# Two attentions of a Flamingo block on one core: score banks five and three, and a new order of work on four engines

## The chip, the cores and the metric

The kernel runs on one core of a Trainium2 chip. The metric is the device time of one execution in microseconds, the median of several runs; shorter is better. The profile shows one execution, in which every time is counted from the first instruction of the program.

## What is computed

Everything is in float32. Batch 64, 128 tokens, 128 channels; a context of 77 tokens with 64 channels for each batch entry.

```python
def _mha(x, y, ...):                      # 16 heads of 32
    xn = _ln(x, lnx_g, lnx_b); yn = _ln(y, lny_g, lny_b)
    q, k, v = xn @ wq, yn @ wk, yn @ wv   # per head
    a = softmax(q @ k.T * D ** -0.5)
    if causal:
        a = a * mask                      # after the softmax
    x_out = x + (a @ v) @ li1_w + li1_b
    h = gelu(_ln(x_out, ln3_g, ln3_b) @ li2_w + li2_b)
    return x_out + h @ li3_w + li3_b

x1 = _ln(_layernorm(x), ln1_g, ln1_b)
x1 = x1 + _mha(x1, x1, a1_..., causal=True)      # first attention and its MLP
x1 = _ln(x1, ln2_g, ln2_b)
x1 = x1 + _mha(x1, ctx_512, a2_..., causal=False) # second attention and its MLP
x = x + tanh(g_xattn) * x1
x = x + tanh(g_ffn) * moe(_layernorm(x))          # 8 experts, the best 2 of each token
```

## The kernel before

The program runs its stages one after the other: weights, first attention (`a1`), its MLP, second attention (`a2`), its MLP with the gate, then the expert stage. The change touches only the function `attention`, which is called once for each attention, with `self_attn` true in the first. There are no loops on the chip in it: each engine has its instructions written out in the order of the Python code, and takes them strictly in that order; semaphores hold an instruction back until its data are there and its buffer is free. That written order is all that sets the order of the work.

The 64 batch entries are taken in 16 groups of 4 (`g`), the 16 heads in 4 lots of 4 (`c`). One pair (g, c) is a **period**, number n = 4g + c; each engine has a function `period(g, c)`. In a period the attention of lot n is worked out, and on the side a quarter of the projections of the next group: lot c of q and k, and batch entry c of v (in the second attention v and k come two at a time, v in even and k in odd periods). The steps, with the engine that does each and the names used below:

- **scores(n)** (TensorE, line 413): 16 products of q and k, four banks of PSUM `ps_s`, one for each head j of the lot. **max j** (DVE, 688): row maxima, from PSUM. **exp j** (ScalarE, 570): four activations, one for each batch entry, each with its row sum.
- **t j** (TensorE, 422): four transposes of the exponentials of head j into a bank. DVE takes it to SBUF (697, with the mask in the first attention; 701 in the second).
- **rd** (TensorE, 431): transposes of the reciprocals of the row sums. Ahead of it are `reciprocals` (DVE, 708) and `widen` (POOL, 889); ScalarE takes the bank behind it (`take_rden`, 578).
- **o** (TensorE, 446): values times transposed exponentials; DVE multiplies by the reciprocals (`normalise`, 716).
- **l** (TensorE, 455): one quarter of the output projection of the group before; DVE adds the residual (723).
- **q, k, v** (TensorE, 383, 388 or 397, 368 or 376): the projections for group g+1; ScalarE takes q (544) and k (550 or 560), DVE takes v (682).
- **z** and in the second attention **y** (TensorE, 352 and 360), in periods with c = 0: transposes of the normalised inputs of group g+1, taken by ScalarE (534, 540).
- The norms of group g+2: `first_stats`, `first_aggr`, `second_stats`, `second_aggr` on DVE (628 to 668), `first_power`, `first_norm`, `affine`, `second_power`, `second_norm`, `residuals` on POOL (819 to 868).

PSUM has eight banks. Four (`SB`) hold scores: head j of lot n lies in bank (4n + j) mod SB, and `scores(n)` waits for the exponential that frees the last of its banks. The other `NB = 8 - SB` banks are a **ring** for all other products of TensorE: each product takes the next bank in turn, and waits until the product NB places ahead of it has been taken out by ScalarE or DVE:

```python
def score_bank(n, j):
    return ps_s[(n * HPC + j) % SB]
...
if n > 0:
    pe.wait_ge(exped, (n + 1) * HPC - SB)
...
if len(taken) >= NB:
    signal, count = emptied(*taken[-NB])
    pe.wait_ge(signal, count)
```

With SB = 4, `scores(n + 1)`, which TensorE meets at the end of period n, waits for exp 3 of lot n. With SB = 5 the same line makes it wait for exp 2.

Of the kernel before, what the change touches and what calls it, by code (L numbers as in the profile page):

```python
# [25 lines left out]
G = BATCH // BG  # L26
# [183 lines left out]
def attention(nc, d, w, name):  # L210

    self_attn = name == "a1"
# [1 line left out]
    cy = C if self_attn else CTX_C  # L214
    aw = w.attn[name]

    SB = 4
    NB = 8 - SB
    halves = not self_attn
    with ExitStack() as ctx:  # L220
# [124 lines left out]
        def _(pe):  # L345

            def turn_z(g):

                pe.wait_ge(z_done, g + 1)
                bank = take(pe, "z", g)  # L350
                for b in range(BG):
                    last = nc.tensor.transpose(bank[:, bcols(b)], z[:, b, :], w.ident[:, :])
                last.then_inc(z_mm, 1)
# [71 lines left out]
            def turn_rden(n):  # L425

                pe.wait_ge(widened, n + 1)
                bank = take(pe, "rd", n)
                for b in range(BG):
                    wide = rden_wide[:, b, :, :].rearrange("p h d -> p (h d)")  # L430
                    last = nc.tensor.transpose(bank[:, bcols(b)], wide, w.ident[:, :])
                last.then_inc(rden_turned, 1)
# [26 lines left out]
            def project_late(g, c):  # L459
                if c == 0 and g >= 2:  # L460
                    project_out(g - 2, BG - 1)
                elif c > 0 and g >= 1:
                    project_out(g - 1, c - 1)

            def period(g, c):

                n = g * HC + c
                late = n > 0
                ahead = g + 1 < G
                if late:  # L470
                    turn(n - 1, 3)
                    turn_rden(n - 1)
                if c == 0 and ahead:
                    turn_z(g + 1)
                    if not self_attn:
                        turn_y(g + 1)
                project_late(g, c)
                if late:
                    values(n - 1)
                turn(n, 0)  # L480
                if ahead:
                    make_v(g + 1, c)
                turn(n, 1)
                if ahead:
                    make_q(g + 1, c)
                turn(n, 2)
                if ahead:
                    make_k(g + 1, c)
                if n + 1 < G * HC:
                    scores(n + 1)  # L490

            turn_z(0)
            if not self_attn:
# [22 lines left out]
            n = G * HC  # L516
# [9 lines left out]
        def _(act):  # L526
# [53 lines left out]
            def period(g, c):  # L580
                n = g * HC + c
                ahead = g + 1 < G
                exps(n, 0)
                if n > 0:
                    take_rden(n - 1)
                if c == 0 and ahead:
                    take_z(g + 1)
                    if not self_attn:
                        take_y(g + 1)
                exps(n, 1)  # L590
                exps(n, 2)
                exps(n, 3)
                if ahead:
                    take_q(g + 1, c)
                    take_k(g + 1, c)
# [24 lines left out]
        def _(dve):  # L620
# [113 lines left out]
            def period(g, c):  # L734
                n = g * HC + c
                ahead = g + 2 < G
                if n > 0:
                    reciprocals(n - 1)
                maxima(n, 0)
                if ahead and c == 0:  # L740
                    first_stats(g + 2)
                if n > 0:
                    take_turned(n - 1, 3)
                maxima(n, 1)
                maxima(n, 2)
                maxima(n, 3)
                residual_late(g, c)
                if ahead and c == 0:
                    first_aggr(g + 2)
                if n > 0:  # L750
                    normalise(n - 1)
                if ahead and c == 3:
                    second_aggr(g + 2)
                take_turned(n, 0)
                if g + 1 < G:
                    take_v(g + 1, c)
                if ahead and c == 2:
                    second_stats(g + 2)
                take_turned(n, 1)
                take_turned(n, 2)  # L760

            first_stats(0)
            first_aggr(0)
# [38 lines left out]
            n = G * HC  # L802
# [12 lines left out]
        def _(pool):  # L815
# [93 lines left out]
            for g in range(G):  # L909
                for c in range(HC):  # L910
                    if g * HC + c > 0:
                        widen(g * HC + c - 1)
                    if g + 2 >= G:
                        continue
                    if c == 0:
                        first_power(g + 2)
                        first_norm(g + 2)
                    elif c == 1 and self_attn:
                        affine(g + 2)
                    elif c == 2:  # L920
                        residuals(g + 2)
                    elif c == 3:
                        second_power(g + 2)
                        second_norm(g + 2)
            widen(G * HC - 1)
            pool.wait_ge(res_done, G)
            if self_attn:
# [896 lines left out]
```

## Time and profile before

| | us |
|---|---|
| median of three runs | 1916.87 (1915.6 to 1917.48) |
| the profiled execution, its time | 1913.81 |
| its span, first to last instruction | 1912.1 |
| first exponential to the last period's first in the first attention | 67.82 to 603.37 |
| the same in the second attention | 789.02 to 1284.09 |

The profiled execution is thus 1.7 us longer than its span, and 3.1 us under the median of the runs. Over the whole span TensorE is busy 86%, DVE 71%, ScalarE 67% and POOL 43%, but the stages differ: the two attentions are the two stretches where TensorE, DVE and ScalarE all work at once, the MLPs lie between, and the last quarter belongs to the experts. In a row of the timeline stand the start, the length, the engine, line, operation, the tiles written and read with their shapes, how many instructions of a kind were merged, and in brackets how long the engine had been idle before, and what ended that. A float32 matmul shows as two rows on TensorE, so `x8` for l are four products.

### The profile page before, as it was taken

How to read it: one execution, taken by the hardware profiler on the slowest of the kernel's cores; microseconds unless marked ns; L12 is line 12 of the kernel's file. 1: busy time of each engine (PE TensorE's matmuls, PEld its weight loads, DVE VectorE, ACT ScalarE, POOL GpSimd, SP SyncE). 2: the span in 40 equal slices, each digit the busy share in tenths (PEclk: the TensorE clock that was granted, in tenths of full speed). 3: DMA queues.
4: the chain of work that ended last, by engine and by line, in shares of the span. 5: the costliest groups of instructions: out<-in, count | busy, mean ns of one | idle time of the engine just before them, and what ended most of it. 6: DMA issues, size and time to landing. Idle time of an engine off the chain costs nothing. (4 is left out here: it accounts for less than half of the span.)

```text
span 1912.1 us, 51530 instructions
## 1 busy us (share of the span) xinstructions
PE 1643.1 (86%) x17208; PEld 1272.0 (67%) x17208; DVE 1350.1 (71%) x3716; ACT 1271.8 (67%) x5607; POOL 820.4 (43%) x908
## 2 busy tenths in 40 slices
PE   3899999999997897799999999987996079999970
PEld 2466666666666666477777777765774079999970
DVE  2688888888886676688888888875776346676651
ACT  0688888888885442588888888883552056666650
POOL 3454444544420466442424242302331577774625
PEclk9999999999999899899999999998997589999995
DMA  4000000005200000000000000004110133434332
GB/s 94 12 7 13 7 13 7 8 13 168 61 2 2 1 1 1 8 6 4 5 4 6 4 6 4 2 2 122 28 29 11 36 104 119 115 115 120 104 86 81
DMA packets 111410, 73.25 MB, mean 38 GB/s; under 512 B 18272, under 2 KB 104288, under 8 KB 111200
## 3 DMA queue, kind: packets, MB, share of 16 engines
q1 hardware_dynamic: 97552, 46.92, 8.6%
q0 software_dynamic: 9952, 22.04, 4.0%
q8 instruction: 120, 1.97, 0.4%
q10 hardware_dynamic: 3696, 1.58, 0.4%
q14 instruction: 90, 0.74, 0.1%
HBM read 36.94 MB, written 33.55 MB: 37 GB/s over the span
## 5 line engine op out<-in xcount | busy, mean ns | idle before, releaser
L570 ACT ACTIVATE a_e<-a_ps_s,a_nmax 128x128 f32<-128x128 f32 (+1 forms) x2048 | 678.7, 392 | 122.9 <-DVE a_nmax L688 105.2
L570 ACT ACTIVATION_READ_ACCUMULATOR a_e<-a_ps_s,a_nmax 128x1 f32 x2048 | 518.8, 254 | 0.0
L422 PEld LDWEIGHTS a_ring<-ident,a_e 128*128 128x128 f32 (+1 forms) x2048 | 225.8, 144 | 195.4 <-ACT a_e L570 131.2
L688 DVE TENSOR_REDUCE a_nmax<-a_ps_s 128x4 f32<-128x512 f32 (+1 forms) x512 | 273.1, 574 | 111.0 <-PE a_ps_s L413 111.0
L422 PE MATMUL a_ring<-ident,a_e 128*128 128x128 f32 (+1 forms) x2048 | 327.8, 285 | 16.8 <-ACT a_e L570 16.3
L889 POOL COPY a_rden_wide<-a_rden 128x512 f32<-128x512 f32 x128 | 78.1, 610 | 434.1 <-DVE a_rden L708 434.1
L1645 ACT ACTIVATE moe_h<-moe_ps_h,moe_w 128x128 f32<-128x128 f32 x640 | 182.5, 368 | 100.4 <-PE moe_ps_h L1599 100.4
L697 DVE TENSOR_TENSOR a_eT<-a_ring,later 128x512 f32<-128x512 f32 x256 | 173.9, 684 | 22.5 <-PE a_ring L422 21.4
L701 DVE COPY a_eT<-a_ring 77x512 f32<-77x512 f32 x256 | 169.6, 680 | 18.3 <-PE a_ring L422 13.9
L1599 PE MATMUL moe_ps_h<-moe_xT,moe_w 128*128 128x128 f32 x1280 | 171.4, 278 | 5.6 <-ACT moe_xT L1635 5.6
L413 PEld LDWEIGHTS a_ps_s<-a_k,a_q 32*128 32x128 f32 x4096 | 128.3, 187 | 65.8 <-issue 53.9
L1522 POOL DMA_INDIRECT moe_back<-y_slots,slot x128 | 126.3, 987 | 105.2 <-DVE xr L1705 63.3
L1611 PE MATMUL moe_ps_y<-moe_w,moe_h 128*128 128x128 f32 x1280 | 169.4, 276 | 0.3 <-ACT moe_h L1645 0.3
L1599 PEld LDWEIGHTS moe_ps_h<-moe_xT,moe_w 128*128 128x128 f32 x1280 | 157.2, 194 | 6.9 <-ACT moe_xT L1635 6.9
L1508 POOL DMA_INDIRECT x_slots<-xo,slot x128 | 127.4, 995 | 73.5 <-issue 38.5
L1611 PEld LDWEIGHTS moe_ps_y<-moe_w,moe_h 128*128 128x128 f32 x1280 | 156.1, 192 | 0.5 <-ACT moe_h L1645 0.5
L413 PE MATMUL a_ps_s<-a_k,a_q 32*128 32x128 f32 (+1 forms) x4096 | 148.4, 281 | 7.3 <-ACT a_e L570 5.0
L446 PE MATMUL a_ring<-a_eT,a_v 128*32 128x128 f32 (+1 forms) x4096 | 138.3, 276 | 2.3 <-DVE a_eT L697 1.3
L455 PE MATMUL a_ring<-a_li,a_oT 128*128 128x128 f32 x1024 | 135.9, 277 | 1.8 <-DVE a_oT L716 1.8
L383 PE MATMUL a_ring<-a_zT,a_wq 128*128 128x512 f32 x256 | 134.1, 607 | 0.7 <-ACT a_zT L534 0.7
L1674 DVE COPY moe_w<-w 128x516 f32 x160 | 70.6, 441 | 81.5 <-issue 64.3
L455 PEld LDWEIGHTS a_ring<-a_li,a_oT 128*128 128x128 f32 x1024 | 124.5, 193 | 3.3 <-DVE a_oT L716 2.3
(193 smaller groups left out, 2933.8 us busy)
## 6 DMA issues: line engine op xcount, KB each, us to landing
x_slots<-zeros SPq DMA_DIRECT2D x4, 2560.0 KB, 20.6
moe_x<-x_slots SPq DMA_DIRECT2D x160, 64.0 KB
y_slots<-moe_y SPq DMA_DIRECT2D x160, 64.0 KB
a_xin<-in_x SPq DMA_DIRECT2D x16, 256.0 KB, 2.9
a2m_xin<-in_x SPq DMA_DIRECT2D x16, 256.0 KB, 2.9
out<-xr POOLq DMA_DIRECT2D x8, 512.0 KB, 4.7
w<-in_W SPq DMA_DIRECT2D x1, 2048.0 KB
w<-in_W SPq DMA_DIRECT2D x8, 256.0 KB
```

The costliest lines, as they stand in the source:

```text
L383: nc.tensor.matmul(bank[:, :], aw.wq[:, bcols(c)], zT[:, :], start=True, stop=True).then_inc(q_mm, 1)
L413: last = nc.tensor.matmul(score_bank(n, j)[:, bcols(b, keys)], q[p][rows, c, bcols(b)], k[p][rows, c, bcols(b, keys)], start=True, stop=True)
L422: last = nc.tensor.transpose(bank[0:keys, bcols(b)], e[:, j, b, :], w.ident[:, :])
L446: last = nc.tensor.matmul(bank[rows, bcols(b)], v[p][:, b, h * HEAD_D:(h + 1) * HEAD_D], eT[:, c % 2 * HPC + j, bcols(b)], start=True, sto ...
L455: last = nc.tensor.matmul(bank[:, 0:C], oT[g % 2][:, c, bcols(b)], aw.li1[:, c, :], start=(c == 0), stop=(c == HC - 1))
L570: last = nc.scalar.activation(e[:, j, b, :], score_bank(n, j)[:, bcols(b, keys)], ACT.Exp, bias=nmax[:, j, b:b + 1], accum_out=den[:, c * ...
L688: nc.vector.tensor_reduce(nmax[:, j, :], s, axis=AX.X, op=ALU.max, negate=True).then_inc(maxed, 1)
L697: nc.vector.tensor_tensor(dst.rearrange("t (b s) -> t b s", s=SEQ), bank[:, :].rearrange("t (b s) -> t b s", s=SEQ), over_batches(w.later[ ...
L701: nc.vector.tensor_copy(dst, bank[0:keys, :]).then_inc(turned_out, 1)
L1599: last = nc.tensor.matmul(ps_h[p][:, f * P:(f + 1) * P], w1[k][:, f * P:(f + 1) * P], xT[p][:, :], start=True, stop=True)
L1611: last = nc.tensor.matmul(ps_y[k][:, 0:C], h[p][:, f, :], w2[k][:, f * C:(f + 1) * C], start=(f == 0), stop=(f == FC - 1))
L1645: last = nc.scalar.activation(h[p][:, f, :], ps_h[p][:, f * P:(f + 1) * P], ACT.Relu, bias=w1[k][:, FF + f:FF + f + 1])
```

## The change

In the first attention five PSUM banks hold scores and three are left for the ring; in the second it stays four and four. The order of work is written apart for the two attentions on each engine:

- First attention, TensorE: in place of t3, rd, z, l, o now t3, l, z, rd, o; and `scores(n + 1)` stands ahead of k, not behind it. ScalarE: z ahead of rd. DVE: max 0, reciprocals, max 1, t3, l, max 2, normalise, t0, v, max 3, t1, t2; `first_stats` at the period's start, `second_stats` in c = 1 (was 2), `second_aggr` in c = 2 (was 3). POOL: `second_power` and `second_norm` in c = 2 (was 3), `residuals` in c = 3 (was 2).
- Second attention, TensorE: z and y ahead of rd (were behind). DVE: `first_stats` and `second_stats` at the start of their periods, `second_aggr` behind max 0, `first_aggr` ahead of l. POOL: `residuals` in c = 1 (was 2). ScalarE as before.

```diff
--- before.py
+++ after.py
@@ -214,7 +214,7 @@
     cy = C if self_attn else CTX_C
     aw = w.attn[name]
 
-    SB = 4
+    SB = 5 if self_attn else 4
     NB = 8 - SB
     halves = not self_attn
     with ExitStack() as ctx:
@@ -469,12 +469,19 @@
                 ahead = g + 1 < G
                 if late:
                     turn(n - 1, 3)
-                    turn_rden(n - 1)
-                if c == 0 and ahead:
-                    turn_z(g + 1)
-                    if not self_attn:
+                if self_attn:
+                    project_late(g, c)
+                    if c == 0 and ahead:
+                        turn_z(g + 1)
+                    if late:
+                        turn_rden(n - 1)
+                else:
+                    if c == 0 and ahead:
+                        turn_z(g + 1)
                         turn_y(g + 1)
-                project_late(g, c)
+                    if late:
+                        turn_rden(n - 1)
+                    project_late(g, c)
                 if late:
                     values(n - 1)
                 turn(n, 0)
@@ -484,10 +491,12 @@
                 if ahead:
                     make_q(g + 1, c)
                 turn(n, 2)
-                if ahead:
+                if ahead and not self_attn:
                     make_k(g + 1, c)
                 if n + 1 < G * HC:
                     scores(n + 1)
+                if ahead and self_attn:
+                    make_k(g + 1, c)
 
             turn_z(0)
             if not self_attn:
@@ -581,12 +590,13 @@
                 n = g * HC + c
                 ahead = g + 1 < G
                 exps(n, 0)
+                if c == 0 and ahead and self_attn:
+                    take_z(g + 1)
                 if n > 0:
                     take_rden(n - 1)
-                if c == 0 and ahead:
+                if c == 0 and ahead and not self_attn:
                     take_z(g + 1)
-                    if not self_attn:
-                        take_y(g + 1)
+                    take_y(g + 1)
                 exps(n, 1)
                 exps(n, 2)
                 exps(n, 3)
@@ -734,30 +744,54 @@
             def period(g, c):
                 n = g * HC + c
                 ahead = g + 2 < G
-                if n > 0:
-                    reciprocals(n - 1)
-                maxima(n, 0)
                 if ahead and c == 0:
                     first_stats(g + 2)
-                if n > 0:
-                    take_turned(n - 1, 3)
-                maxima(n, 1)
-                maxima(n, 2)
-                maxima(n, 3)
-                residual_late(g, c)
-                if ahead and c == 0:
-                    first_aggr(g + 2)
-                if n > 0:
-                    normalise(n - 1)
-                if ahead and c == 3:
-                    second_aggr(g + 2)
-                take_turned(n, 0)
-                if g + 1 < G:
-                    take_v(g + 1, c)
-                if ahead and c == 2:
-                    second_stats(g + 2)
-                take_turned(n, 1)
-                take_turned(n, 2)
+                if self_attn:
+                    maxima(n, 0)
+                    if n > 0:
+                        reciprocals(n - 1)
+                    maxima(n, 1)
+                    if n > 0:
+                        take_turned(n - 1, 3)
+                    residual_late(g, c)
+                    maxima(n, 2)
+                    if ahead and c == 2:
+                        second_aggr(g + 2)
+                    if ahead and c == 0:
+                        first_aggr(g + 2)
+                    if n > 0:
+                        normalise(n - 1)
+                    take_turned(n, 0)
+                    if g + 1 < G:
+                        take_v(g + 1, c)
+                    maxima(n, 3)
+                    if ahead and c == 1:
+                        second_stats(g + 2)
+                    take_turned(n, 1)
+                    take_turned(n, 2)
+                else:
+                    if ahead and c == 2:
+                        second_stats(g + 2)
+                    if n > 0:
+                        reciprocals(n - 1)
+                    maxima(n, 0)
+                    if ahead and c == 3:
+                        second_aggr(g + 2)
+                    if n > 0:
+                        take_turned(n - 1, 3)
+                    maxima(n, 1)
+                    maxima(n, 2)
+                    maxima(n, 3)
+                    if ahead and c == 0:
+                        first_aggr(g + 2)
+                    residual_late(g, c)
+                    if n > 0:
+                        normalise(n - 1)
+                    take_turned(n, 0)
+                    if g + 1 < G:
+                        take_v(g + 1, c)
+                    take_turned(n, 1)
+                    take_turned(n, 2)
 
             first_stats(0)
             first_aggr(0)
@@ -915,13 +949,13 @@
                     if c == 0:
                         first_power(g + 2)
                         first_norm(g + 2)
-                    elif c == 1 and self_attn:
+                    if c == 1 and self_attn:
                         affine(g + 2)
-                    elif c == 2:
-                        residuals(g + 2)
-                    elif c == 3:
+                    if c == (2 if self_attn else 3):
                         second_power(g + 2)
                         second_norm(g + 2)
+                    if c == (3 if self_attn else 1):
+                        residuals(g + 2)
             widen(G * HC - 1)
             pool.wait_ge(res_done, G)
             if self_attn:
```

How this moves instructions, at the three places that the prediction speaks of. The names are those of the tiles without buffer numbers (`a_ring` the ring, `a_ps_s` the score banks, `a_e` exponentials, `a_eT` transposed exponentials, `a_nmax` maxima). The line numbers are those of each file, so the same step has a higher one behind the change.

TensorE, first attention, a period with c = 1, before (scores at its start, then t3, rd, l, o, t0, v, t1, q, t2, k):

```order
L413 MATMUL a_ps_s<-a_k,a_q 128x128 x16
L422 MATMUL a_ring<-ident,a_e 128x128 x4
L431 MATMUL a_ring<-ident,a_rden_wide 128x128 x4
L455 MATMUL a_ring<-a_li,a_oT 128x128 x4
L446 MATMUL a_ring<-a_eT,a_v 32x128 x16
L422 MATMUL a_ring<-ident,a_e 128x128 x4
L368 MATMUL a_ring<-a_wv,a_zT 128x512
L422 MATMUL a_ring<-ident,a_e 128x128 x4
L383 MATMUL a_ring<-a_zT,a_wq 128x512
L422 MATMUL a_ring<-ident,a_e 128x128 x4
L388 MATMUL a_ring<-a_zT,a_wk 128x512
```

The same period on TensorE with the change:

```order
L422 MATMUL a_ring<-ident,a_e 128x128 x4
L455 MATMUL a_ring<-a_li,a_oT 128x128 x4
L431 MATMUL a_ring<-ident,a_rden_wide 128x128 x4
L446 MATMUL a_ring<-a_eT,a_v 32x128 x16
L422 MATMUL a_ring<-ident,a_e 128x128 x4
L368 MATMUL a_ring<-a_wv,a_zT 128x512
L422 MATMUL a_ring<-ident,a_e 128x128 x4
L383 MATMUL a_ring<-a_zT,a_wq 128x512
L422 MATMUL a_ring<-ident,a_e 128x128 x4
L413 MATMUL a_ps_s<-a_k,a_q 128x128 x16
L388 MATMUL a_ring<-a_zT,a_wk 128x512
```

l has come ahead of rd, and the scores, at the end of the period now, ahead of k.

DVE, first attention, a period with c = 1, before:

```order
L708 RECIPROCAL a_rden<-a_den 128x16
L688 TENSOR_REDUCE a_nmax<-a_ps_s 128x4
L697 TENSOR_TENSOR a_eT<-a_ring,later 128x512
L688 TENSOR_REDUCE a_nmax<-a_ps_s 128x4 x3
L723 TENSOR_TENSOR xo<-a_ring,xo 128x128
L716 TENSOR_TENSOR a_oT<-a_ring,a_norm 128x512
L697 TENSOR_TENSOR a_eT<-a_ring,later 128x512
L682 TENSOR_TENSOR a_v<-a_ring,a_bv 128x512
L697 TENSOR_TENSOR a_eT<-a_ring,later 128x512 x2
```

The same on DVE with the change (the aggregates of `second_aggr` come one period later, in c = 2):

```order
L698 TENSOR_REDUCE a_nmax<-a_ps_s 128x4
L718 RECIPROCAL a_rden<-a_den 128x16
L698 TENSOR_REDUCE a_nmax<-a_ps_s 128x4
L707 TENSOR_TENSOR a_eT<-a_ring,later 128x512
L733 TENSOR_TENSOR xo<-a_ring,xo 128x128
L698 TENSOR_REDUCE a_nmax<-a_ps_s 128x4
L726 TENSOR_TENSOR a_oT<-a_ring,a_norm 128x512
L707 TENSOR_TENSOR a_eT<-a_ring,later 128x512
L692 TENSOR_TENSOR a_v<-a_ring,a_bv 128x512
L698 TENSOR_REDUCE a_nmax<-a_ps_s 128x4
L665 BN_STATS a_st<-a_x 128x6 x4
L707 TENSOR_TENSOR a_eT<-a_ring,later 128x512 x2
```

The maxima, three in a row before, are now one by one between the other steps, the last of them behind v; the reciprocals stand behind the first.

TensorE, second attention, a period with c = 0, before:

```order
L422 MATMUL a_ring<-ident,a_e 77x128 x4
L431 MATMUL a_ring<-ident,a_rden_wide 128x128 x4
L352 MATMUL a_ring<-ident,a_z 128x128 x4
L360 MATMUL a_ring<-ident,a_yn 128x77 x2
L455 MATMUL a_ring<-a_li,a_oT 128x128 x4
L446 MATMUL a_ring<-a_eT,a_v 32x128 x16
```

And with the change:

```order
L422 MATMUL a_ring<-ident,a_e 77x128 x4
L352 MATMUL a_ring<-ident,a_z 128x128 x4
L360 MATMUL a_ring<-ident,a_yn 128x77 x2
L431 MATMUL a_ring<-ident,a_rden_wide 128x128 x4
L455 MATMUL a_ring<-a_li,a_oT 128x128 x4
L446 MATMUL a_ring<-a_eT,a_v 32x128 x16
```

The transposes of z and y have come ahead of rd.

## Rows read from the trace of the kernel before

**Rows 1.** Engines by window: length, busy PE, PEld, DVE, ACT, POOL, PEclk, DMA.
```profile
300.00:400.00 100.00, 98.47 (x1151) 68.44 (x1151) 83.64 (x192) 87.54 (x414) 46.84 (x54) 1.00 0.04 10
```

**Rows 2.** Timeline, ScalarE, first attention: starts of four periods, one period's steps.
```profile
202.71 0.37 ACT L570 ACTIVATE a_e<-a_ps_s,a_nmax 128x128 f32<-128x128 f32 x1 [0.94 <-DVE a_nmax L688]
...
211.97 0.37 ACT L570 ACTIVATE a_e<-a_ps_s,a_nmax 128x128 f32<-128x128 f32 x1 [1.17 <-DVE a_nmax L688]
...
220.24 0.37 ACT L570 ACTIVATE a_e<-a_ps_s,a_nmax 128x128 f32<-128x128 f32 x1 [0.94 <-DVE a_nmax L688]
...
222.10 0.39 ACT L570 ACTIVATE a_e<-a_ps_s,a_nmax 128x128 f32<-128x128 f32 x1
...
226.21 0.79 ACT L544 ACTIVATE a_q<-a_ring,a_bq 128x512 f32<-128x512 f32 x1
226.78 0.80 ACT L550 ACTIVATE a_k<-a_ring,a_bk 128x512 f32<-128x512 f32 x1
228.52 0.37 ACT L570 ACTIVATE a_e<-a_ps_s,a_nmax 128x128 f32<-128x128 f32 x1 [0.94 <-DVE a_nmax L688]
```

**Rows 3.** Timeline, TensorE, first attention: a period with c = 0, then c = 1.
```profile
203.03 0.66 PE L431 MATMUL a_ring<-ident,a_rden_wide 128*128 128x128 f32 x4 [0.51 <-POOL a_rden_wide L889]
203.53 0.60 PE L352 MATMUL a_ring<-ident,a_z 128*128 128x128 f32 x4
203.96 1.06 PE L455 MATMUL a_ring<-a_li,a_oT 128*128 128x128 f32 x8
...
209.05 1.02 PE L388 MATMUL a_ring<-a_zT,a_wk 128*128 128x512 f32 x2
...
212.03 1.06 PE L455 MATMUL a_ring<-a_li,a_oT 128*128 128x128 f32 x8
...
223.68 0.66 PE L422 MATMUL a_ring<-ident,a_e 128*128 128x128 f32 x4
224.17 1.02 PE L383 MATMUL a_ring<-a_zT,a_wq 128*128 128x512 f32 x2
...
226.56 1.17 PE L413 MATMUL a_ps_s<-a_k,a_q 32*128 32x128 f32 x32
```

**Rows 4.** Timeline, POOL, first attention, end of c = 3.
```profile
199.30 3.12 POOL L819 TENSOR_SCALAR a_z<-a_x,a_mv,a_rstd 128x128 f32<-128x128 f32 x4
```

**Rows 5.** Timeline, DVE, first attention, c = 2.
```profile
223.91 0.68 DVE L682 TENSOR_TENSOR a_v<-a_ring,a_bv 128x512 f32<-128x512 f32 x1
224.50 0.86 DVE L655 BATCH_NORM_STATS2 a_st<-a_x 128x6 f32<-128x128 f32 x4
```

**Rows 6.** Timeline, TensorE, first attention, last group.
```profile
592.22 2.09 PE L413 MATMUL a_ps_s<-a_k,a_q 32*128 32x128 f32 x32 [0.83 <-ACT a_e L570]
```

**Rows 7.** Timeline, ScalarE, second attention: starts of a group's periods, z.
```profile
913.65 0.33 ACT L570 ACTIVATE a_e<-a_ps_s,a_nmax 128x77 f32<-128x77 f32 x1 [0.41 <-DVE a_nmax L688]
...
915.35 0.61 ACT L534 ACTIVATE a_zT<-a_ring 128x512 f32<-128x512 f32 x1
...
922.41 0.33 ACT L570 ACTIVATE a_e<-a_ps_s,a_nmax 128x77 f32<-128x77 f32 x1 [1.35 <-DVE a_nmax L688]
...
937.39 0.33 ACT L570 ACTIVATE a_e<-a_ps_s,a_nmax 128x77 f32<-128x77 f32 x1 [1.36 <-PE a_ring L422]
...
945.40 0.33 ACT L570 ACTIVATE a_e<-a_ps_s,a_nmax 128x77 f32<-128x77 f32 x1 [0.41 <-DVE a_nmax L688]
```

**Rows 8.** Timeline, TensorE, second attention: a period with c = 0, one step of c = 3.
```profile
913.94 0.66 PE L431 MATMUL a_ring<-ident,a_rden_wide 128*128 128x128 f32 x4 [0.28 <-POOL a_rden_wide L889]
...
915.13 1.13 PE L455 MATMUL a_ring<-a_li,a_oT 128*128 128x128 f32 x8
916.19 1.08 PE L446 MATMUL a_ring<-a_eT,a_v 77*32 77x128 f32 x32
...
942.96 0.79 PE L397 MATMUL a_ring<-a_yT,a_wk 64*128 64x154 f32 x8 [0.33 <-DVE a_eT L701]
```

**Rows 9.** Timeline, DVE, second attention, c = 3.
```profile
941.06 0.36 DVE L665 BATCH_NORM_AGGREGATE a_mv<-a_st 77x2 f32<-77x6 f32 x4
```

## The prediction

> **What bounds the kernel now.** I read the engines by window first, to see whether one is full, and then the timeline of single periods, engine by engine, to see who waits for whom. In the steady stretch of the first attention no engine is simply full: ScalarE is busy 87.5% and DVE 83.6%, and TensorE's 98.5% is a modelled figure, while the granted clock is 1.00 [rows 1]. So the period has to be taken apart.
>
> ScalarE shows the cause. From one period's first exponential to the next are 8.28 us (220.24 to 228.52), of which ScalarE stands still 0.94 at the end, each time until DVE has the first maximum [rows 2]. The chain is: exp 0 to exp 3 with the copy for rd (5.97, from 220.24 to 226.21), then `scores(n+1)`, which starts at 226.56 because with four banks it waits for exp 3, then max 0, then exp 0 at 228.52, which is 1.96 behind the start of the scores [rows 2, 3]. The q and k copies lie inside that 1.96 and cost nothing. With c = 0 the period is 9.26 (202.71 to 211.97) [rows 2]. There TensorE stands 0.51 in front of rd, because POOL widens the reciprocals late: it is in the 3.12 us of `second_norm` until 202.42 [rows 3, 4]. From then on that period is TensorE's.
>
> That period also gives TensorE's floor. From l at 203.96 to the next l at 212.03 TensorE did each step of a plain period once, with no wait seen: 8.07. z adds 0.43 (203.53 to 203.96) [rows 3]. So TensorE alone needs 8.07, or 8.50 with c = 0. This caps the change: the 0.94 of ScalarE cannot all come back, since only 8.28 - 8.07 = 0.21 of it is not also TensorE's work.
>
> In the second attention a group has periods of 8.76 (c = 0), 7.49 and 7.49 (c = 1, 2 together 14.98, from 922.41 to 937.39), and 8.01 (c = 3) [rows 7]. With c = 0 TensorE again waits for the widened reciprocals; with c = 3 it waits 0.33 in front of k for DVE's take-out of t1, which came late as `second_aggr` was ahead of t0 on DVE [rows 8, 9].
>
> **The change, part by part.**
>
> *Five banks, scores ahead of k.* `scores(n+1)` now waits for exp 2, one exp j (4.11 / 3 = 1.37, from 222.10 to 226.21 [rows 2]) earlier. The old chain falls under TensorE's floor, so the next longest loop decides. It goes through k, which ScalarE takes ahead of exp 0 of the next period: k on TensorE 1.02 and 0.04 for the handing over, ScalarE's k 0.57 (its distance from q), exp 0 and the rd copy 1.86 (220.24 to 222.10), exp 1 1.37, exp 2 until t2 may start 1.58 (as exp 1 to t1, 222.10 to 223.68), t2 0.49 (223.68 to 224.17), scores at most 1.17: 8.10 [rows 2, 3]. So I take 8.10 for a plain period, a gain of 0.18, and not TensorE's 8.07.
>
> *Three ring banks.* Each product now waits for the third before it. With a plain period laid out from t3 at 0 (l 0.49, rd 1.47, o 1.92, t0 2.93, v 3.42, t1 4.29, q 4.77, t2 5.64, scores 6.13, k 7.22) I went through all eleven waits. Most have 0.4 us or more to spare. Tight are two. t3 waits for ScalarE's q, which is behind exp 3, which is behind max 3, now behind v on DVE: v is written 1.06 after 3.42, DVE's v 0.60 (223.91 to 224.50 [rows 5]), max 3 0.73, exp 3 1.37, q 0.79 [rows 2] and 0.05: 8.02, so 0.08 to spare. And with c = 1, k waits for t1 behind `second_stats` (0.86 [rows 5]) with about nothing to spare. I count the ring at 0 because the other loops cover it; if that cover is gone, each 0.1 costs 0.1 in each of 61 periods.
>
> *l ahead of rd, z ahead of rd, `second_norm` in c = 2.* With c = 0 the widening no longer meets `second_norm`, and l and z stand ahead of rd anyway. The period falls from 9.26 to TensorE's 8.50, or by the loop through k with z's copy in it to at most 8.58. I take 8.55: a gain of 0.71. POOL in c = 2 has about 4.2 us of `second_power` and `second_norm` and is done 0.7 ahead of the next period; its `residuals` in c = 3 are read a group later.
>
> *The sum of the first attention.* Thirteen groups (2 to 14) at 0.71 + 3 x 0.18 = 1.25 give 16.2. Groups 0 and 1 have no or few l and no late norm: 8 periods at 0.18, 1.4. In the last group there are no q, k and v; the chain exp 0 and copy 1.86, exp 1 1.37, to t2 1.58, t2 0.49, scores to exp 0 1.96 is 7.26 against 8.28 now [rows 2, 3]; with 0.1 for rd behind a later reciprocal that is 0.9 for each of three periods, 2.7. Together 20.3.
>
> *The second attention.* With z and y ahead of rd the 0.28 of waiting shown there is covered [rows 8], but o, fourth behind z in the ring, then waits for ScalarE's copy of z, which still follows exp 0 and the rd copy. That copy ends at 915.96 (915.35 + 0.61), so o can start at 916.01 in place of 916.19 [rows 7, 8]. The gain with c = 0 is thus 0.18, not 0.28. `second_aggr` behind max 0 takes the wait at k away: c = 3 comes to about c = 1's 7.49, a little less as rd is earlier, 7.45: a gain of 0.55. c = 1 gains 0.05 from `first_aggr` ahead of l, c = 2 nothing. Twelve groups (2 to 13) at 0.78, and c = 3 of group 1: 9.9. Bounds: c = 0 between 0 and 0.28, c = 3 between the 0.33 of the wait [rows 8] and 0.6, so 4 to 12.
>
> Nothing is added and no DMA moves. The sum is 30.2 off the profiled execution's 1913.8: 1883.6. The median of the runs lies 3.1 above that execution, so **1887** for a median.
>
> A rule against this change: the Trainium skill, Perfetto Trace Analysis, section Matmuls, wants independent groups of products to rotate through different PSUM banks, so that taking out one overlaps the next. By it, a ring of three in place of four should bring waits back on TensorE; the second rival says what that would cost here. What I find in the rows is that a take-out ends within some 1.4 us of its product's start, and three banks give at least that.
>
> **The rivals.**
>
> 1. *Plain periods gain nothing.* The loop through k is 8.10 only if each of its seven handings-over is as short as before. Another 0.03 at six of them makes it 8.28. For it: k is now the last product, and ScalarE must take it ahead of exp 0. Against: the parts are from rows where the same waits are seen. Then 47 plain periods (39, and the 8 of groups 0 and 1) lose 0.18, 8.5 in all: 1895.
> 2. *Slower: max 3 comes late.* DVE has max 3 behind normalise, t0 and v; exp 3, q and the bank of t3 hang on it, with 0.08 to spare. If one more DVE row the length of the statistics (0.86 [rows 5]) comes ahead of max 3, plain periods are 8.88, 0.60 over now: 47 of them are 28, c = 0 adds 1, the last group and the second attention give back 12.6: some 16 slower, 1933. It decides from a delay of about 0.6. For it: DVE's order is new there, and it is busy 83.6%. Against: laid out row by row the delay is not there, and `second_stats`, the one row of that length near it, stands behind max 3.
> 3. *TensorE's clock falls.* In the last group, where TensorE waits three times in a period, one set of scores took 2.09 in place of 1.17 [rows 6, 3], the 1.2 GHz level. At 0.92 for each of 61 periods the gain of 30 would turn into a loss of 26: 1943; 33 such periods are the break-even. Against: TensorE will wait less, not more. The Trainium skill, TensorE: Matmul & The Clock Gate, section A second HAM failure mode: psum-queue depth-cycling, tells of such falls where TensorE stands briefly between groups as it cycles through PSUM; the granted clock of 1.00 [rows 1] does not bear it out for steady periods as they are.
> 4. *The second attention gives nothing*, since another wait ends as late: 1897.
> 5. *It gives more*: the first attention comes to TensorE's floor (0.03 in 47 and 0.05 in 13 periods), the last group keeps its clock (0.92), and the second attention reaches its upper bound: 5 in all, 1882.
>
> **Numbers.** Forecast 0.60, rival 1 0.15, rival 2 0.05, rival 3 0.02, rival 4 0.08, rival 5 0.10. The predicted time is the forecast's. The range 1880 to 1898 takes in rivals 1, 4 and 5 and leaves out 2 and 3 and mixtures of 1 and 4. A measurement can tell some 0.2%, 4 us, from no change. Faster by more than that hold all but 2, 3 and small remainders: 0.91; within it 0.03; slower 0.06.
>
> **What would show it.** Starts of exp 0 in the first attention 8.10 apart, 8.55 with c = 0, and near 7.35 in the last group; ScalarE's wait ahead of exp 0 gone, in its place one of about 0.5 ahead of k and one ahead of exp 3. TensorE with next to no idle time. In the second attention 8.6, 7.45, 7.5, 7.45, with a wait ahead of o. Waits of TensorE on DVE's oT or eT in the first attention would prove the ring wrong, and half clock there rival 3.

## The result, and the profile after it

The changed kernel takes 1898.63 us (median of four runs, 1894.7 to 1899.74) against 1916.6 (1915.6 to 1917.48): a ratio of 0.9903, 95% interval 0.9886 to 0.992. It is faster by 18 us; 30 were forecast, and the time lies just above the range. A second set of runs gave 1898.13 against 1916.87, 0.9901 (0.9881 to 0.9921).

The profiled execution shows which stages gave the time. Its span is 1897.0, 15.1 less than before. The table has distances between starts of exp 0, from the timeline of ScalarE; "group 0 to 15" is from the first exp 0 of group 0 to that of group 15:

| | before | forecast | after |
|---|---|---|---|
| first attention, plain period | 8.28 | 8.10 | 8.26 to 8.27 |
| first attention, c = 0 | 9.25 | 8.55 | 8.75 |
| last group: three periods together | 25.75 | 23.0 | 22.46 |
| second attention, c = 0, 1, 2, 3 | 8.76, 7.48, 7.50, 8.01 | 8.58, 7.44, 7.49, 7.46 | 8.67, 7.43, 7.49, 7.42 |
| first attention, group 0 to 15 | 509.81 | 492.2 | 502.81 |
| second attention, group 0 to 15 | 473.03 | 463.1 | 463.84 |

The first attention up to its last group gave 7.0 where 17.6 were forecast; its last group 3.3 for 2.7; the second attention 9.2 for 9.9. These are 19.5, 10.7 short of 30.2, and the 10.7 lie in two rows: 47 plain periods gained 0.01 and not 0.18 (8.0), 13 periods with c = 0 gained 0.50 and not 0.71 (2.7). Against the 19.5 stand, in this execution, a first exponential that starts 0.9 later, 0.1 more between the attentions, and 3.3 more from the second attention's last period to the end; the change touches neither of the last two stretches.

The windows of the first attention answer to [rows 1]. Columns as there:

```profile
300.00:400.00 100.00, 100.00 (x1187) 69.67 (x1185) 87.19 (x198) 90.21 (x422) 47.22 (x54) 1.00 0.04 10
```

The clock is at its upper level as before. ScalarE is busier (90.21 for 87.54), so there is more work in each microsecond, but not much more. The timeline of ScalarE over one plain period, c = 1 into c = 2, says what it now waits for; it answers to [rows 2]:

```profile
244.15 0.69 ACT L559 ACTIVATE a_k<-a_ring,a_bk 128x512 f32<-128x512 f32 x1 [0.68 <-PE a_ring L388]
244.74 0.36 ACT L579 ACTIVATE a_e<-a_ps_s,a_nmax 128x128 f32<-128x128 f32 x1
...
246.11 0.61 ACT L587 ACTIVATE a_norm<-a_ring 128x512 f32<-128x512 f32 x1
246.58 0.39 ACT L579 ACTIVATE a_e<-a_ps_s,a_nmax 128x128 f32<-128x128 f32 x1
...
247.95 0.42 ACT L579 ACTIVATE a_e<-a_ps_s,a_nmax 128x128 f32<-128x128 f32 x1
...
249.70 0.37 ACT L579 ACTIVATE a_e<-a_ps_s,a_nmax 128x128 f32<-128x128 f32 x1 [0.19 <-DVE a_nmax L698]
...
251.08 0.70 ACT L553 ACTIVATE a_q<-a_ring,a_bq 128x512 f32<-128x512 f32 x1
252.41 0.69 ACT L559 ACTIVATE a_k<-a_ring,a_bk 128x512 f32<-128x512 f32 x1 [0.63 <-PE a_ring L388]
253.00 0.36 ACT L579 ACTIVATE a_e<-a_ps_s,a_nmax 128x128 f32<-128x128 f32 x1
```

The wait of 0.94 ahead of exp 0 is gone. In its place are 0.63 ahead of k, which TensorE (line 388) ends, and 0.19 ahead of exp 3: the two waits that the prediction named. So the loop through k is closed by waits, as forecast; but it takes 253.00 - 244.74 = 8.26. The same stretch on TensorE, and below it the weight loads that belong to it, answers to [rows 3]:

```profile
249.56 0.66 PE L422 MATMUL a_ring<-ident,a_e 128*128 128x128 f32 x4
250.15 1.17 PE L413 MATMUL a_ps_s<-a_k,a_q 32*128 32x128 f32 x32
251.25 1.12 PE L388 MATMUL a_ring<-a_zT,a_wk 128*128 128x512 f32 x2
252.21 0.60 PE L422 MATMUL a_ring<-ident,a_e 128*128 128x128 f32 x4
252.65 1.06 PE L455 MATMUL a_ring<-a_li,a_oT 128*128 128x128 f32 x8
```

```profile
249.56 0.42 PEld L422 LDWEIGHTS a_ring<-ident,a_e 128*128 128x128 f32 x4 [0.70 <-ACT a_e L579]
250.15 0.98 PEld L413 LDWEIGHTS a_ps_s<-a_k,a_q 32*128 32x128 f32 x32 [0.17 <-issue]
251.25 0.30 PEld L388 LDWEIGHTS a_ring<-a_zT,a_wk 128*128 128x128 f32 x2
...
252.54 0.97 PEld L455 LDWEIGHTS a_ring<-a_li,a_oT 128*128 128x128 f32 x8
```

The loop closes without a gap. t2 waits for exp 2 (0.70 on PEld, line 422) and starts 249.56; the scores start 0.59 behind it, k 1.10 behind the scores, ScalarE's k 1.16 behind k, exp 0 0.59 behind that. With 1.84 from exp 0 to exp 1 (246.58 - 244.74), 1.37 to exp 2 and 1.61 to t2 it is 8.26. Two terms are larger than forecast by a tenth: t2 to scores 0.59 (0.49 taken), and k 1.16 (1.06 taken). The scores took 1.10 of the 1.17 allowed, and the other four are within 0.03. TensorE's matmuls show no idle time in the window either (100.00 above), so these rows alone do not tell whether this loop or TensorE's own work bounds; the run with the scores ahead of t2, below, does. In the weight rows one sees where the tenths are: l's weights start 0.11 ahead of its matmuls, those of the scores and of the k behind them start with the matmul and not ahead.

With c = 0, rd follows z with no wait, so the widening no longer holds TensorE, as in [rows 3, 4] it did:

```profile
202.98 0.60 PE L352 MATMUL a_ring<-ident,a_z 128*128 128x128 f32 x4
203.42 0.60 PE L431 MATMUL a_ring<-ident,a_rden_wide 128*128 128x128 f32 x4
```

The period is the same loop and ScalarE's copy of z in it, 8.75. In the second attention o waits for the copy of z, as forecast; TensorE, and ScalarE's row that ends the wait (they answer to [rows 7, 8]):

```profile
904.90 1.08 PE L446 MATMUL a_ring<-a_eT,a_v 77*32 77x128 f32 x32 [0.44 <-ACT a_zT L543]
```

```profile
903.66 0.61 ACT L587 ACTIVATE a_norm<-a_ring 128x512 f32<-128x512 f32 x1
904.14 0.62 ACT L543 ACTIVATE a_zT<-a_ring 128x512 f32<-128x512 f32 x1
```

The copy ends at 904.76 and o starts 0.14 later, where the forecast had 0.05: so c = 0 gained 0.09 and not 0.18. In the last group the three sets of scores all take 1.17; the 2.09 of [rows 6] does not come again. The granted clock was 0.50 in 592.00 to 594.40 before, and is 1.00 from 585 to 595 now. 0.9 of this group's 3.3 is that one set of scores.

### The profile page after: what moved, and what is told of

Read it like the earlier page. It is cut to its first block and busy times, and to the rows that moved or that the text cites. A ratio compares the mean times of both kernels' runs of the same rounds, so it can differ in the third digit from the quotient of the medians.

```text
span 1897.0 us, 51531 instructions
## 1 busy us (share of the span) xinstructions
PE 1645.0 (87%) x17208; PEld 1271.4 (67%) x17208; DVE 1360.7 (72%) x3716; ACT 1275.5 (67%) x5607; POOL 825.9 (44%) x908
## 5 line engine op out<-in xcount | busy, mean ns | idle before, releaser
L579 ACT ACTIVATION_READ_ACCUMULATOR a_e<-a_ps_s,a_nmax 128x1 f32 x2048 | 503.0, 246 | 0.0
L698 DVE TENSOR_REDUCE a_nmax<-a_ps_s 128x4 f32<-128x512 f32 (+1 forms) x512 | 280.7, 569 | 39.0 <-PE a_ps_s L413 39.0
L726 DVE TENSOR_TENSOR a_oT<-a_ring,a_norm 128x512 f32<-128x512 f32 x128 | 88.5, 692 | 61.9 <-PE a_ring L446 41.9
```

The lines of the kernel that those rows point to most:

```text
L579: last = nc.scalar.activation(e[:, j, b, :], score_bank(n, j)[:, bcols(b, keys)], ACT.Exp, bias=nmax[:, j, b:b + 1], accum_out=den[:, c * ...
L698: nc.vector.tensor_reduce(nmax[:, j, :], s, axis=AX.X, op=ALU.max, negate=True).then_inc(maxed, 1)
```

## The experiments

Ratios are to the kernel before, measured beside them on the same chip.

**The second attention alone.** The kernel before, with only the second attention's order changed. The diff is shortened.

```diff
 # e1_second_alone: before, and where not self_attn
-                    turn_rden(n - 1); turn_z(g + 1); turn_y(g + 1)
+                    turn_z(g + 1); turn_y(g + 1); turn_rden(n - 1)
 # and the change's DVE order and POOL's residuals in c = 1
```

> The change in the second attention alone; the first has the banks and the order of before. All theories: periods of the first attention as before (8.28 plain, 9.25 with c = 0), of the second as with the change (8.67, 7.43, 7.49, 7.42). If the two halves of the change simply add, this is the second attention's 9 us: about 1907.5, and what is left to the whole change (18) is the first attention's.

Measured: 1906.84 (1905.3 to 1908.03), ratio 0.9954 (0.9937 to 0.997). The second attention's periods are those of the change (8.67, 7.43, 7.49, 7.42), the first's those of before (8.28, 9.25). So the second attention's part does by itself what it does in the change, some 9 us, and the rest of the 18 is the first attention's.

**k ahead of the scores again.** The change, with TensorE's old order of these two in the first attention.

```diff
-                if ahead and not self_attn:
+                if ahead:
                     make_k(g + 1, c)
                 if n + 1 < G * HC:
                     scores(n + 1)
-                if ahead and self_attn:
-                    make_k(g + 1, c)
```

> The whole change, but in the first attention k is ahead of the scores on TensorE again. Theory L (the loop through k binds: k's take-out ahead of exp 0, exps, t2, scores, k): k is taken out at once, and the loop closes through max 0 in its place, 3.21 from exp 0 to exp 2, 1.61 to t2, 0.49 to k, 0.96 to the scores, 1.97 to exp 0: 8.24, so no change (1896 to 1899), and ScalarE's wait moves from k to exp 0. Theory P (TensorE's own work in the new order takes 8.27): the end of the period is as before, where TensorE's work was 8.07: plain periods 8.07 to 8.1, about 9 us faster. Theory R (the ring of three holds TensorE back): 8.27 as now, with the same waits.

Measured: 1952.54 (1948.88 to 1955.07), ratio 1.0184 (1.0167 to 1.0201): slower, and the expectations all missed. Periods are 9.49, 9.74, 8.97 and 8.97. TensorE and DVE at one place:

```profile
251.45 1.13 PE L388 MATMUL a_ring<-a_zT,a_wk 128*128 128x512 f32 x2 [0.24 <-DVE a_eT L705]
252.51 1.17 PE L413 MATMUL a_ps_s<-a_k,a_q 32*128 32x128 f32 x32
```

```profile
250.12 0.68 DVE L696 TENSOR_REDUCE a_nmax<-a_ps_s 128x4 f32<-128x512 f32 x1
250.72 1.28 DVE L705 TENSOR_TENSOR a_eT<-a_ring,later 128x512 f32<-128x512 f32 x2
```

I had overlooked the ring. k takes the bank of t1, three products back; DVE takes t1 out at 250.72, behind max 3, and k starts 251.45. The scores stand behind k, the next maxima behind the scores, and max 3 behind v: another loop, through the ring. With k behind the scores, as in the change, that wait lies where the scores have covered it. So the change's order of scores and k is not a refinement: with three ring banks and this DVE order it is worth 54 us.

**The new order with four and four banks.**

```diff
-    SB = 5 if self_attn else 4
+    SB = 4
```

> The whole change, but with four score banks and a ring of four in the first attention. Theory L: the scores wait for exp 3 again, and k, still behind them, comes later still: 5.95 from exp 0 to the end of exp 3, 0.35 to the scores, 1.10 to k, 1.16 to its take-out, 0.59 to exp 0: 9.15 in a plain period, some 45 to 55 us slower than the change, about 1945 to 1955. Theory R: a bank more in the ring, so 8.1 or less, about 1888. Theory P: 8.27 unchanged.

Measured in a single run: 1972.48, against 1916.06 for the kernel before. Plain periods are 9.46, c = 0 is 9.90. The scores wait for exp 3, which waits for max 3, which stands behind v on DVE:

```profile
252.64 0.66 PE L422 MATMUL a_ring<-ident,a_e 128*128 128x128 f32 x4
254.43 1.17 PE L413 MATMUL a_ps_s<-a_k,a_q 32*128 32x128 f32 x32 [1.13 <-ACT a_e L579]
```

The loop's direction was expected, its size not: I had put plain periods at 9.15, with 5.95 from exp 0 to the end of exp 3, and here exp 0 to q is 6.35 (247.81 to 254.16).

**Five banks in the old order.**

```diff
-    SB = 4
+    SB = 5 if self_attn else 4
```

> The kernel before with five score banks and a ring of three in the first attention, and nothing else. Theory L: the loop through max 0 as in e2, 8.24 in a plain period against 8.28; with c = 0 the late widening stays, 9.2 to 9.25; the last group gets shorter by 3: 1911 to 1914. Theory P: 8.07 in plain periods, 1905. Theory R: the ring waits now meet the order of before, plain periods above 8.28, slower than before.

Measured: 1930.17 (1928.14 to 1930.53), ratio 1.0071 (1.0054 to 1.0088), slower than before, as theory R has it. A group has 9.56, 8.26, 8.91 and 8.62. With c = 1, where DVE has nothing extra, the period is 8.26, hardly under the old 8.27. In c = 2 DVE has `second_stats` ahead of t1, and TensorE waits for t1's bank at k (DVE's rows, then TensorE's):

```profile
195.45 0.86 DVE L655 BATCH_NORM_STATS2 a_st<-a_x 128x6 f32<-128x128 f32 x4
196.23 1.27 DVE L697 TENSOR_TENSOR a_eT<-a_ring,later 128x512 f32<-128x512 f32 x2
```

```profile
196.96 1.13 PE L388 MATMUL a_ring<-a_zT,a_wk 128*128 128x512 f32 x2 [0.39 <-DVE a_eT L697]
```

So banks and order pay only together. In the first attention the banks alone cost 14 us; the order alone costs 56, and that with the second attention's 9 of gain in it; both together gain 9 (1906.84 with the second attention alone, 1898 with all). The Trainium skill, Perfetto Trace Analysis, section Matmuls, would have products rotate through different banks; this run, with one bank less in the ring, shows a wait where a take-out stands late in its engine's order, and by the change's rows three are enough where it does not.

**Scores behind k, but ahead of t2.** If the loop through k is the bound, and its two tenths lie at the borders of the scores, then k must leave the place behind them. TensorE ends its period q, k, scores, t2, and DVE takes t2 out a period later, so that no bank of the ring comes late. The diff is shortened.

```diff
 # TensorE, first attention
-                turn(n, 2); scores(n + 1); make_k(g + 1, c)
+                make_k(g + 1, c); scores(n + 1); turn(n, 2)
 # DVE, first attention
-                    maxima(n, 0); reciprocals(n - 1); maxima(n, 1)
-                    take_turned(n - 1, 3)
+                    reciprocals(n - 1); maxima(n, 0)
+                    take_turned(n - 1, 2); take_turned(n - 1, 3)
+                    maxima(n, 1)
...
-                    take_turned(n, 1); take_turned(n, 2)
+                    take_turned(n, 1)
```

> The change, but in the first attention TensorE ends a period with q, k, scores, t2 in place of q, t2, scores, k, and DVE takes t2 behind max 0 of the next period. k is then out before ScalarE wants it, its bank is third behind v and no longer behind t1, and the scores still wait for exp 2 alone. Theory L (the loop through k, 8.27, binds the change): both loops fall under TensorE's own work, so plain periods of 8.1 and 8.55 to 8.65 with c = 0; some 9 us faster than the change, about 1889. Theory P (TensorE's work in the new order is 8.27): 8.25 or more, 1898. Theory R (the ring of three holds it back wherever something moves, as it did with k ahead of the scores): a wait of TensorE for DVE's take-out again, over 8.3, slower than the change.

Measured: 1888.09 (1887.59 to 1892.4), ratio 0.9848 (0.9832 to 0.9865), 10 under the change (1898.13 on the same chip); 7.1 of them lie between the first attention's first and last exp 0 (525.27 to 518.17). Plain periods 8.19, c = 0 8.68, last group 7.38, 7.10, 7.10. ScalarE takes q and k one behind the other, with no wait at k, and TensorE has no gap:

```profile
248.62 0.70 ACT L554 ACTIVATE a_q<-a_ring,a_bq 128x512 f32<-128x512 f32 x1
249.19 0.71 ACT L560 ACTIVATE a_k<-a_ring,a_bk 128x512 f32<-128x512 f32 x1
```

```profile
255.20 1.02 PE L388 MATMUL a_ring<-a_zT,a_wk 128*128 128x512 f32 x2
256.15 1.17 PE L413 MATMUL a_ps_s<-a_k,a_q 32*128 32x128 f32 x32
257.25 1.09 PE L422 MATMUL a_ring<-ident,a_e 128*128 128x128 f32 x8
```

k took 1.12 behind the scores and takes 1.02 ahead of them: this confirms that term of the loop. The weights of t1, which in the change waited for exp 1 and started with the matmul, now start 0.21 ahead of it:

```profile
253.90 0.60 PE L422 MATMUL a_ring<-ident,a_e 128*128 128x128 f32 x4
```

```profile
253.69 0.57 PEld L422 LDWEIGHTS a_ring<-ident,a_e 128*128 128x128 f32 x4 [0.45 <-ACT a_e L580]
```

So no exponential holds t1 or t2 any longer, and TensorE's own work is the bound, at 8.19. The loop through k, which bounds the change, lay only 0.07 above that. The period does not come to the floor of 8.07 of [rows 3].

**z and y ahead of the rd copy on ScalarE, in the second attention.**

```diff
-                if c == 0 and ahead and self_attn:
+                if c == 0 and ahead:
                     take_z(g + 1)
+                    if not self_attn:
+                        take_y(g + 1)
                 if n > 0:
                     take_rden(n - 1)
-                if c == 0 and ahead and not self_attn:
-                    take_z(g + 1)
-                    take_y(g + 1)
```

> The change, but in the second attention ScalarE takes z and y ahead of rd with c = 0, as it does in the first. If o there waits for z's bank alone (0.44 in the profile), the period with c = 0 falls from 8.67 to 8.25 to 8.3, TensorE's own work, in 13 groups: 5 us faster than the change, about 1893.5. If rd's copy, now later, holds the normalising and with it t0's or v's bank, it stays at 8.6 or more and the time at 1898.

Measured: 1890.96 (1890.16 to 1893.86), ratio 0.9867 (0.9849 to 0.9884). Periods with c = 0 are 8.19, for 8.67, and o no longer waits:

```profile
899.54 1.13 PE L455 MATMUL a_ring<-a_li,a_oT 128*128 128x128 f32 x8
900.63 1.08 PE L446 MATMUL a_ring<-a_eT,a_v 77*32 77x128 f32 x32
```

The order that the change left as it was on ScalarE held back 0.48 in each of twelve groups, 5.8; in the medians it is 7.

**Both.** The last two edits together; run a second time with the kernel below.

> e5 and e6 together. The two act in different stages, so their gains add: 14 us faster than the change, about 1884. If TensorE's clock or the expert stage took it back, less.

> The kernel with both edits (e7) once more, beside e9 on the same chip: 1883 by either theory, plain periods 8.19, c = 0 at 8.69, in the second attention 8.19, 7.43, 7.49, 7.43.

Measured: 1883.41 (1880.79 to 1884.38), ratio 0.982 (0.9803 to 0.9837); again 1884.86 (1884.1 to 1886.56), ratio 0.9832 (0.9819 to 0.9845). Periods 8.19 and 8.69, in the second attention 8.19, 7.43, 7.49, 7.43. This version is faster than both kernels. In the stages the two gains add: the first attention's exp 0 rows span 518.18, as with the first edit alone, and the second's groups 0 to 15 take 457.91, as with the second edit alone (457.85). In the medians it is 14.7 of the 10.0 and 7.2 that they gave singly; the 2.5 between are within the spread of single runs (1887.59 to 1892.4 with the first edit).

**The change once more**, beside these on one chip, gave the second set at the top.

> The change as it is, to have it beside the others on the same chip: 1898, with 8.27, 8.75 and 8.67 as the periods.

**q behind the scores.** What are the 0.12 between 8.19 and the floor? To both edits, this adds: q goes behind the scores, k stays ahead of them, and ScalarE takes k, then q. The diff is shortened.

```diff
-                make_q(g + 1, c); make_k(g + 1, c); scores(n + 1); turn(n, 2)
+                make_k(g + 1, c); scores(n + 1); make_q(g + 1, c); turn(n, 2)
```

> Both edits together (e7), and in the first attention TensorE ends its period k, scores, q, t2 in place of q, k, scores, t2; ScalarE takes k, then q. With scores ahead of t2 TensorE is contiguous at 8.19, which is 0.12 above the floor of 8.07 read from the kernel before. Theory A: the 0.12 belongs to what stands behind the scores. Behind them the weight loads lose their lead over the matmuls (l's weights start 0.03 ahead of l there, 0.11 ahead with the change), and short products, t2, t3 and l, pay for it one after the other (0.49, 0.49, 0.96 in place of 0.44, 0.44, 0.89) until a product 512 wide lets the lead grow again. With q behind the scores, q pays 0.10 once, and t2, t3 and l cost 0.44, 0.44, 0.89: plain periods 8.12, c = 0 at 8.61, some 60 periods at 0.07, 4 less than e7: 1879. Theory B: the 0.12 belongs to the scores themselves and to rd ahead of o (0.53 in place of 0.43), whatever stands behind: 8.19 plain as in e7, 1883. If ScalarE or the ring comes in (l waits for q's bank, which ScalarE empties last), periods are longer than 8.19 and TensorE shows a wait at l.

Measured: 1894.51 (1893.66 to 1895.27), ratio 0.9879 (0.9864 to 0.9894), slower than the version with both edits. Plain periods are 8.35, so theories A and B both missed. Periods are over 8.19, as in the third case; TensorE's matmul rows show no wait at l, but its weight rows show a gap of 0.21 there. TensorE, then its weight loads:

```profile
251.63 1.13 PE L383 MATMUL a_ring<-a_zT,a_wq 128*128 128x512 f32 x2
252.59 1.04 PE L422 MATMUL a_ring<-ident,a_e 128*128 128x128 f32 x8
253.62 1.13 PE L455 MATMUL a_ring<-a_li,a_oT 128*128 128x128 f32 x8
```

```profile
252.59 0.80 PEld L422 LDWEIGHTS a_ring<-ident,a_e 128*128 128x128 f32 x7 [0.29 <-issue]
253.59 0.97 PEld L455 LDWEIGHTS a_ring<-a_li,a_oT 128*128 128x128 f32 x8 [0.21 <-issue]
```

A tenth came on top at q (0.96 to t2, where q takes 0.86 ahead of a k), so it does belong to the place behind the scores. But t2, t3 and l got none back: t2 and t3 take 1.03 and l 0.97, where they took 0.98 and 0.96 with both edits. That is the 0.16 from 8.19 to 8.35. The small gap ahead of l's weights would fit the ring, as l needs the bank of q, which ScalarE takes out last; no run separates that from the lost lead, and the makeup of the 0.12 stays open.

## Why the prediction was wrong

- **The old bound and what replaces it**: right in kind. The wait for max 0 is gone; the waits ahead of k and exp 3 stand where they were named, and the ring shows no wait of TensorE on DVE in plain periods. Rival 2 (max 3 late) and rival 3 (half clock) did not come in the steady periods; max 3 cost 0.19 ahead of exp 3, off the loop.
- **The failed step: "8.10"**, the loop through k in a plain period. The loop was the right one and two of its seven terms were too small, "k on TensorE 1.02 and 0.04" (measured 1.16) and "t2 0.49" (0.59). Both were read from other neighbours [rows 3]: t2's 0.49 is t1's, in front of a q that uses all 128 rows, and k's 1.02 is that of a k behind t2. In the new order the scores, 32 rows a product, stand between t2 and k, and each of these two crossings costs a tenth. The trace of before had shown it: k to scores is 0.95 and more, where q, of the same shape, takes 0.86 in front of a product of 128 rows. So 0.18 became 0.01 in 47 periods. That is the price of rival 1, given 0.15 (8.5 there, 8.0 measured; it kept the gain of c = 0, hence 1895 against 1898.6). Its reason was six small delays; it was two places.
- **TensorE's floor, "8.07"**, was read from the old order and taken over for the new one. With the scores ahead of t2, where its matmul rows show no wait, TensorE's own work is 8.19. For the change's own order an estimate is 8.17: its 8.26 less the 0.09 by which v, t1 and q take longer there (0.87, 0.48, 0.90 for 0.86, 0.44, 0.86 with the scores ahead of t2), as t1 and t2 wait for exponentials. So even with a loop of 8.10 the 0.18 would not all have come.
- **c = 0**: the wait at rd went, as said. "8.55" is the same loop with z's copy, and was too small for the same reason: 8.75.
- **Last group**: forecast 2.7, measured 3.3, but 0.9 of it is the set of scores that took 2.09 before and 1.17 now, which the forecast had left out of its sum, to rival 5. It was hardly chance: the three profiles with four score banks in the first attention have such sets in the last group (2.09 before, 1.78 with the second attention alone, 2.09 and 1.75 with four and four banks), the nine with five banks have none over 1.18. The order itself gave 2.4, 0.3 short of its term; the total is above it only through the other.
- **Second attention**: 9.2 for 9.9. c = 0 gave half of its term, 0.09 for 0.18, as o starts 0.14 behind z's copy and not 0.05: 1.1 less in twelve groups. c = 3 gave 0.59 for 0.55, and c = 1 its 0.05.
- **The rule on banks**: the ring was rightly put at no cost, but only in the change's own order. The run with k ahead shows that a wait on t1 was nearer than I had seen. Nor is a take-out done "within some 1.4 us of its product's start": with c = 1 in the change t1 starts at 248.18 and DVE has it out at about 251.04 (250.36 and 0.68), 2.86 later, 0.21 ahead of the weights of the k that takes its bank (251.25).

## What to carry to other kernels

When a step is moved, take its duration from a row where its neighbours are those of the new place: here two tenths at the borders of a product of another shape ate a gain that all eleven waits of the ring had left standing. A loop with seven hand-overs and 0.18 to spare has a margin of 0.03 each, and such a forecast deserves a rival as likely as itself. And banks and order are one choice: here, in the first attention, each alone lost, and a step that an engine takes late in its order has to be off the ring's next reuse.

## What the runs showed of the hardware

Going from products of 128 rows to products of 32 rows and back cost TensorE about 0.1 us on either side, and it is no wait in the profile: t2 takes 0.59 to the scores and 0.49 to q, k 1.12 behind the scores and 1.02 ahead of them. Behind the scores a transpose lost less: in the kernel before, t3 takes 0.49 to 0.50 there, where t1 takes 0.44 to q with its weights ahead. In the weight rows, the loads of the scores and of the product behind them start with the matmul, those of l, rd and z 0.11 ahead of it. No run separates the change of shape from this lost lead. The Trainium skill, TensorEngine Tiling (Array Packing), section Key Properties, says that changing the tiling mode, not just the tile, drains the TensorE; the tenths on both sides of the scores agree with that rule. The granted clock stayed 1.00 in the steady stretch, before and after. In the last group of the kernel before it was 0.50 from 592.00 to 594.40, the 1.2 GHz level, behind a period in which TensorE had waited 0.71, 0.74 and 0.83; with the change, with waits of 0.17, 0.49 and 0.74, it stayed 1.00 from 585 to 595.
